# Folding x as its channel tiles come, with the mean and the scale applied after the fold

## The chip, the cores and the metric

The kernel runs on the 8 cores of one Trainium2 chip. Each core computes one of the 8 images of the batch, with the same program and the same weights, and no core talks to another. The metric is the device time of the slowest core, in microseconds. TensorE (PE in the profile) multiplies, VectorE (DVE), ScalarE (ACT) and GpSimd (POOL) do the elementwise work, and SyncE (SP) issues nearly all the DMAs.

## The reference

```
x = x + attention(group_norm(x))     # q, k, v, softmax, 12 heads of 64, projection
x = x + filter(group_norm(x))        # below; 768 channels, 32 x 32 pixels, 32 groups

filter: xf = rfft2(x)                            # per channel, ortho
        per block of 96 channels (8 blocks), complex:
          h = xf @ w1 + b1;  h = h * (|h| > 0.01);  y = h @ w2 + b2
        irfft2(y)
```

Group norm subtracts a group's mean and divides by its standard deviation. The forward transform is linear, and the mean touches only frequency zero.

## The kernel before

The work goes in four stages, each with its own block per engine: queries, keys and values (`qkv_stage`), attention (`attend_stage`), the output projection with the residual (`project_stage`), and the filter (`filter_stage`). Every fp32 operand of a matmul is split into a rounded part and a rest ("high" and "low"), so a product is three matmuls.

Each engine runs its own instructions strictly in the order of the code and waits on semaphores that the others raise. `act.wait_ge(q, n)` holds ScalarE, and all that stands behind it there, until `q` reaches `n`.

**Projection.** x has six channel tiles of 128 channels by 1024 pixels. There are 12 items: item s makes half (512 pixels) of channel tile s // 2. TensorE runs items 0 to 3 together, and from item 4 on one after the other, 18 matmuls each (six input tiles by three products). VectorE then adds bias and residual into `x1` (L1027) and takes the statistics (L1030). Items wait in a ring of five PSUM banks. After item 5 the first half of the channels (tiles 0 to 2) is complete: VectorE aggregates its statistics, two small batches of matmuls (L105) average them over the groups, ScalarE takes a square root (L143), and VectorE a reciprocal (`rstd`).

**Fold.** The 32 x 32 transform is done on four quarter images: sums and differences of the upper and lower half of the rows, then of the left and right half of each (`fold_step`, L865 to L873, six operations). In the first half VectorE normalises a tile (L1040) and folds it; GpSimd folds one of the three. Then TensorE transposes the folded image in eight pieces (`turn_tile`, L888, three transposes each) through two PSUM banks, ScalarE copies the rounded part out (`turned_high`, L894) and VectorE the rest (`turned_low`, L899). A piece can be transposed only when the piece two before it has been taken by `turned_low`. `TURNED` says after which input tile of which item a piece is transposed.

**Tables of the transform.** `df`, the forward transform, comes in four pieces through two staging buffers (`staged`, L967); ScalarE rounds each (L995), GpSimd makes its rest (L976, `d_lo`), and SP loads the third piece once the first rest is made, the fourth once the second is.

**Filter.** It runs twice, for the first and the second four blocks. For block j and step n the letters of the table `ORDER` are: F forward transform (L1224, PSUM `ps_f`, evicted by L1315 and L1399), A first weight (L1242), M mask (L1407, L1409), H split of the masked values (L1336, L1415), B second weight (L1260), I inverse (L1279), E unfolding into `x1`, T transposes of the second half's folded image, N normalising of the second half (L1391), G its group statistics, D splitting of the inverse's table. Small letters belong to the turn before. All engines walk the same list, each doing its own part of a letter. The second half is folded by GpSimd (L865 to L873 in `filter_stage`'s own block) while the first pass runs.

**SP in the filter.** It loads weights block by block (`load_w1`, `load_w2`). Its first load waits for `a_out`, which ScalarE sets to its starting value when it enters the filter stage, thus behind its last `turned_high`:

```
sp.wait_ge(a_out, after(k - 1, FI, 4 * j + 3))        # in load_w1
...
for q, n in ((f_hi, FI), (a_out, FI), ...): act.sem_inc(q, n)   # ScalarE, first lines of its block
```

## Time and profile before

| | us |
|---|---|
| median of 3 runs | 639.42 |
| lowest, highest | 638.25, 642.67 |
| the profiled execution | 638.07 |
| span of its slowest core (core 6) | 636.3 |
| spans of the eight cores | 627.8 to 636.3 |

The span runs from the first to the last instruction of a core; the execution's own time is 1.8 us more than the longest span. By the page TensorE is busy 95% of the span, VectorE 70%, ScalarE 61%, GpSimd 21%. A busy TensorE may still run at the lower of two clocks: the granted clock is printed as a share of the full one.

### The profile page before, as it was taken

What the parts mean: (1) busy time and instruction counts of PE and PEld (TensorE: products, weight loads), DVE (VectorE), ACT (ScalarE), POOL (GpSimd) and SP (SyncE); (2) the same over time, 40 slices, a digit from 0 to 9 for tenths busy, and PEclk for the clock granted to TensorE, in tenths of its full rate; (3) what the DMA queues carried; (4) which work ended last, traced back from release to release, by engine and by line L of the source; (5) the groups of instructions that cost most, each with busy time, mean ns of one, the idle gap of its engine ahead of it and who ended that gap; (6) DMA issues with size and microseconds to landing.
All of it is one profiled execution on the core that took longest, in us unless ns stands there. A gap on an engine that the chain in (4) does not pass through costs nothing.

```text
span 635.4 us, 8823 instructions; the slowest of 8 cores (627.8 to 636.3 us)
## 1 busy us (share of the span) xinstructions
PE 604.8 (95%) x3179; PEld 500.5 (79%) x3179; DVE 443.9 (70%) x646; ACT 385.0 (61%) x634; POOL 133.2 (21%) x141
## 2 busy tenths in 40 slices
PE   5999999999989999999999999999989888899996
PEld 4889999787877777776777777777768687899985
DVE  4854323544257888887888888875777779786775
ACT  2554321323358998887889898899701245855761
POOL 3100000000030033112213202020546049324015
PEclk8899999999999999999999999999999898899999
DMA  8277989573365684486386367100160071032002
GB/s 233 71 227 227 260 180 246 186 215 114 121 171 146 148 176 125 86 179 144 65 190 161 71 145 163 40 17 18 47 213 27 1 205 30 16 104 86 1 2 99
DMA packets 62018, 78.74 MB, mean 124 GB/s; under 512 B 10100, under 2 KB 44788, under 8 KB 61848
## 3 DMA queue, kind: packets, MB, share of 16 engines
q1 hardware_dynamic: 60104, 72.76, 43.5%
q0 software_dynamic: 1872, 5.43, 3.3%
q8 instruction: 25, 0.41, 0.3%
q14 instruction: 17, 0.14, 0.1%
HBM read 51.83 MB, written 26.29 MB: 123 GB/s over the span
## 4 chain that ended last, share of the span: by engine, by line
PE 78%; DVE 8%; ACT 5%; issue 3%; POOL 2%; DMA 2%; POOLq 0%; SPq 0%; ACTq 0%; DVEq 0%
PE a_ps L589 14%; PE a_ps L592 8%; PE a_ps_m L191 6%; PE a_ps L237 6%; PE a_ps L722 6%; PE a_ps L721 6%; PE a_ps L720 6%; PE a_ps L238 6%; PE f_ps_b L1260 4%; PE f_ps_i L1279 4%; PE f_ps_f L1224 3%; PE f_ps_a L1242 3%; PE p_ps L1059 2%; POOL p_wl L973 2%; ACT x L248 1%
## 5 line engine op out<-in xcount | busy, mean ns | idle before, releaser
L225 DVE TENSOR_REDUCE a_mx<-a_ps_m 128x1 fp32r<-128x1024 f32 x96 | 117.1, 1220 | 34.4 <-PE a_ps_m L191 34.1
L265 DVE TENSOR_TENSOR a_pl<-x,xt 128x1024 fp32r<-128x1024 f32 x96 | 117.4, 1223 | 16.2 <-ACT xt L256 16.1
L248 ACT ACTIVATE x<-a_ps 128x1024 f32<-128x1024 f32 x96 | 97.9, 1020 | 28.8 <-PE a_ps L238 24.6
L256 ACT ACTIVATE xt<-x 128x1024 fp32r<-128x1024 f32 x96 | 101.7, 1059 | 2.8
L589 PE MATMUL a_ps<-vd,xt 128*128 128x512 f32 x288 | 87.3, 391 | 0.0
L237 PE MATMUL a_ps<-a_q,a_k 128*128 128x512 f32 x192 | 76.4, 398 | 3.2 <-ACT x L248 1.6
L720 PE MATMUL a_ps<-xt,vd 128*128 128x512 f32 x192 | 75.4, 393 | 0.5 <-ACT x L283 0.5
L722 PE MATMUL a_ps<-a_pl,vd 128*128 128x512 f32 x192 | 75.7, 394 | 0.0
L721 PE MATMUL a_ps<-xt,vd 128*64 128x512 f32 x192 | 75.5, 393 | 0.0
L238 PE MATMUL a_ps<-a_q,a_k 128*128 128x512 f32 x192 | 75.3, 392 | 0.0
L589 PEld LDWEIGHTS a_ps<-vd,xt 128*128 128x128 f32 x288 | 53.9, 188 | 11.8 <-issue 0.3
L191 PE MATMUL a_ps_m<-a_k,a_q 128*128 128x512 f32 x192 | 60.2, 395 | 1.3 <-DVE a_mx L225 1.3
L479 ACT ACTIVATE x<-a_ps,q_bias 128x512 fp32r<-128x512 f32 x24 | 16.3, 688 | 62.8 <-PE a_ps L589 62.8
L589 PE MATMUL a_ps<-rb,xt 128*128 128x512 f32 x144 | 54.1, 389 | 0.0
L592 PE MATMUL a_ps<-xt,vd 128*128 128x256 f32 x288 | 51.9, 283 | 0.0
L565 DVE SCALAR_TENSOR_TENSOR x<-a_ps,q_bias,x 128x512 fp32r<-128x512 f32 x24 | 17.8, 750 | 47.3 <-ACT x L479 47.3
L722 PEld LDWEIGHTS a_ps<-a_pl,vd 128*128 128x128 f32 x192 | 36.0, 188 | 18.3
L237 PEld LDWEIGHTS a_ps<-a_q,a_k 128*128 128x128 f32 x192 | 36.0, 188 | 11.8 <-issue 2.2
L592 PEld LDWEIGHTS a_ps<-xt,vd 128*128 128x128 f32 x288 | 45.0, 192 | 0.2
L191 PEld LDWEIGHTS a_ps_m<-a_k,a_q 128*128 128x128 f32 x192 | 35.2, 188 | 11.1 <-issue 2.5
L720 PEld LDWEIGHTS a_ps<-xt,vd 128*128 128x128 f32 x192 | 36.0, 188 | 9.6 <-issue 0.7
L238 PEld LDWEIGHTS a_ps<-a_q,a_k 128*128 128x128 f32 x192 | 36.1, 188 | 8.0
(170 smaller groups left out, 1062.9 us busy)
## 6 DMA issues: line engine op xcount, KB each, us to landing
qk_scr<-x SPq DMA_DIRECT2D x24, 512.0 KB, 3.6
a_q<-qk_scr SPq DMA_DIRECT2D x36, 256.0 KB, 6.6
a_k<-qk_scr SPq DMA_DIRECT2D x36, 256.0 KB, 7.6
wp<-in_L_conv_w_qkv SPq DMA_DIRECT2D x8, 768.0 KB, 7.8
v_scr<-x SPq DMA_DIRECT2D x24, 256.0 KB, 5.3
vd<-v_scr SPq DMA_DIRECT2D x12, 512.0 KB, 9.3
w_scr<-xt POOLq DMA_DIRECT2D x8, 509.2 KB, 6.8
rb<-rec_scr SPq DMA_DIRECT2D x12, 256.0 KB, 3.9
```

The source lines that it names most:

```text
L191: mm = pe.matmul(att.ps_m[:, h], att.q1[:, r, c * P:(c + 1) * P], att.k1[:, r, h], start=True, stop=True)
L225: dve.reduce_max(att.mx[:, r, c:c + 1], att.ps_m[:, :], axis=AX.X).then_inc(att.max_read, 1)
L237: pe.matmul(att.ps_s[:, s % RS, h], att.k1[:, r, c * P:(c + 1) * P], att.q1[:, r, h], start=True, stop=False)
L238: mm = pe.matmul(att.ps_s[:, s % RS, h], att.k2[:, r, c * P:(c + 1) * P], att.q2[:, r, h], start=False, stop=True)
L248: act.activation(att.prob[:, s % RP, :], att.ps_s[:, s % RS, :], ACT.Exp, scale=1 / math.sqrt(D)).then_inc(att.exp_done, 1)
L256: act.activation(att.ph[:, s % RP, :], att.prob[:, s % RP, :], ACT.Copy).then_inc(att.hi_done, 1)
L265: dve.tensor_tensor(att.pl[:, w, :], att.prob[:, w, :], f(att.ph[:, w, :]), ALU.subtract).then_inc(att.lo_done, 1)
L589: mm = pe.matmul(ps[:, r, :], ww[:, w, t, m * P:(m + 1) * P], xx[:, t, a, :], start=first, stop=last)
L592: mm = pe.matmul(ps[:, r, 0:CW], xx[:, t, h, n:n + P], ww[:, w, t, :], start=first, stop=last)
L720: pe.matmul(ps_o[:, h], vo, ph[:, w, h], start=(c == 0), stop=False)
L721: pe.matmul(ps_o[0:D, h], vl, ph[:, w, h], start=False, stop=False)
L722: pe.matmul(ps_o[:, h], vo, pl[:, w, h], start=False, stop=(c == NT - 1)).then_inc(pv_done, 1)
```

## The change

The second half of the channels is kept in a buffer of its own (`second`), so that it need not wait for the first half's buffer. A tile of x is folded as soon as its two items are added, before the statistics are known. The mean is taken out afterwards, as four means from the one quarter that holds the plain sums (`centre`), and 1/sigma is applied where the forward transform is evicted, as a scale per channel of the block (`flt.rs`). For that, `rstd`, which lies as channel on partition by tile, is written to DRAM and read back as channel of the block by block (`respread_rstd`). Of the first half GpSimd folds tile 0 and VectorE tiles 1 and 2; of the second GpSimd folds all three, at the end of the projection. The quarter with the mean is transposed last (`T_TILES`). The inverse's table comes in three pieces through two buffers. The letter N is gone and G is spread out.

```diff
+def fold_halves(eng, flt, k, t, temps, last=None):
+    ch = k * QT + t
+    done = flt.fold_done[ch]
...
+    lo, hi = flt.x1[:, ch, 0:HALF], flt.x1[:, ch, HALF:N]
+    ops = (ALU.add, ALU.subtract)
+    def halves(n):
+        eng.tensor_tensor(temps[n % len(temps)], lo, hi, ops[n]).then_inc(done, 1)
+    def quarters(n):
+        v = row(temps[n % len(temps)])
+        for m, op in enumerate(ops):
+            eng.tensor_tensor(out(flt.quarter(k, t, 2 * n + m)), v[:, :, 0, :], v[:, :, 1, :], op).then_inc(done, 1)
...
+def centre(dve, flt, k):
+    if k == 0:
+        dve.wait_ge(flt.m4_done, 1)
+    for t in range(QT):
+        ch = k * QT + t
+        dve.wait_ge(flt.fold_done[ch], FOLDS)
+        q = flt.quarter(k, t, 0)
+        dve.tensor_scalar(q, q, flt.m4[:, ch:ch + 1], None, ALU.subtract).then_inc(flt.centred, 1)
...
+def respread_rstd(sp, flt, rs_scr, k, ready):
+    sp.wait_ge(ready, GroupStats.DONE)
+    cs = slice(k * QC, (k + 1) * QC)
+    sp.dma_start(rs_scr[cs].rearrange("(t p) -> p t", p=P), flt.rstd[:, k * QT:(k + 1) * QT], allow_slow_non_contiguous=True).then_inc(flt.rs_stored, 16)
+    sp.wait_ge(flt.rs_stored, 16 * (k + 1))
+    sp.dma_start(flt.rs[:, k * QB:(k + 1) * QB], rs_scr[cs].rearrange("(j b) -> b j", b=BS), allow_slow_non_contiguous=True).then_inc(flt.rs_loaded, 16)
+T_TILES = (2, 3, 4, 5, 6, 7, 0, 1)
...
-        TURNED = {(ITEMS - 2, 3): (0,), (ITEMS - 2, 4): (1,), (ITEMS - 1, 0): (2,), (ITEMS - 1, 1): (3,), (ITEMS - 1, 2): (4,),
-                  (ITEMS - 1, 3): (5, 6), (ITEMS - 1, 4): (7,)}
+        TURNED = {(8, 0): 0, (8, 3): 1, (9, 0): 2, (9, 3): 3, (10, 0): 4, (10, 2): 5, (10, 4): 6, (11, 0): 7}
...
-            for n, (p, t) in enumerate(D_TILES):
-                pool.wait_ge(d_hi, n + 1)
-                pool.tensor_tensor(df[:, 1, p, t, :], stage(n), f(df[:, 0, p, t, :]), ALU.subtract).then_inc(d_lo, 1)
-            pool.wait_ge(norm_done, 1)
-            fold_step(pool, xs, ev, QT - 1, flt.fold_done[QT - 1], 0)
+            pool.wait_ge(wl_done, EARLY + len(PIECES))
+            for k, t in ((0, 0), (1, 0), (1, 1), (1, 2)):
+                pool.wait_ge(add_done, 2 * (k * QT + t) + 2)
+                if (k, t) == (1, 0):
+                    for n, (p, d) in enumerate(D_TILES):
+                        pool.wait_ge(d_hi, n + 1)
+                        pool.tensor_tensor(df[:, 1, p, d, :], stage(n), f(df[:, 0, p, d, :]), ALU.subtract).then_inc(d_lo, 1)
+                    pool.wait_ge(ol_done, 2 * CT)
+                fold_halves(pool, flt, k, t, flt.pool_temp, {QT: 0, QT + 1: QT, QT + 2: QT + 1}.get(k * QT + t))
...
             for s in range(ITEMS):
                 m, h = divmod(s, 2)
-                if s == ITEMS - 2:
-                    for n in range(2):
-                        turned_low(dve, flt, ps_t, 0, n)
+                for t in range(CT):
+                    if (s, t) in TURNED:
+                        turned_low(dve, flt, ps_t, 0, TURNED[s, t])
                 dve.wait_ge(mm_done, s + 1)
...
-                    for n, t in enumerate((QT - 1, *range(QT - 1))):
-                        dve.tensor_scalar(xs[:, t, :], x1[:, t, :], mean[:, t:t + 1], rstd[:, t:t + 1],
-                                          ALU.subtract, ALU.mult).then_inc(norm_done, 1)
...
+                if s in (3, 5):
+                    dve.wait_ge(wl_done, EARLY + len(PIECES))
+                    fold_halves(dve, flt, 0, m, flt.dve_temp, m - 1 if m == 2 else None)
+                if s == G0:
                     group.vector_3(dve)
+                    four_means(dve, flt, 0, group.dve_ready)
+                if s == G0 + 1:
                     group.vector_5(dve)
+                    centre(dve, flt, 0)
+                if s == G0 + 2:
                     group.vector_7(dve)
...
-                    if (s, t) == (G0, QT):
+                    if (s, t) == (G0, CT - 1):
                         group.tensor_2(pe)
-                    if (s, t) == (G0 + 1, 2):
+                    if (s, t) == (G0 + 1, CT - 1):
                         group.tensor_4(pe)
...
             load_w1(0, 0)
             load_w1(0, 1)
             load_w2(0, 0)
+            respread_rstd(sp, flt, rs_scr, 0, flt.first_ready)
             sp.wait_ge(flt.p_mm_done, PROJECT_ITEMS)
...
+                    act.wait_ge(flt.rs_loaded, 16 * (k + 1))
                 act.activation(xf[:, j % 2, 0, 2 * par:2 * par + 2, at:at + cols],
-                               ps_f[0:BS, i % 2, 0:2 * cols].rearrange("p (r n) -> p r n", r=2), ACT.Copy).then_inc(f_hi, 1)
+                               ps_f[0:BS, i % 2, 0:2 * cols].rearrange("p (r n) -> p r n", r=2), ACT.Copy,
+                               scale=flt.rs[:, k * QB + j:k * QB + j + 1]).then_inc(f_hi, 1)
...
             pool.wait_ge(flt.p_mm_done, PROJECT_ITEMS)
+            pool.wait_ge(flt.fold_done[CT - 1], FOLDS)
...
-                for t in range(QT if k + 1 < TURNS else 0):
-                    pool.wait_ge(norm_done, k * QT + t + 1)
-                    fold_step(pool, xs, ev, t, fold_done[t], FOLDS * (k + 1))
```

In `ORDER` the first turn begins `F0.0 F0.1 i2.0 F0.2 F0.3 e2.0 i2.1 e2.1 A0.0 F1.0 G1.0 F1.1 A0.1 G2.0 M0.0` in place of `G1.0 F0.0 F0.1 G2.0 i2.0 G3.0 F0.2 F0.3 e2.0 i2.1 e2.1 A0.0 G4.0 G5.0 G6.0 F1.0 G7.0 F1.1 N0.0 A0.1 M0.0`, and `B1.4 D0.0 H2.1` becomes `B1.4 D0.1 H2.1`, with D0.0 moved ahead to F3.2.

On GpSimd, from the last rests of the projection's weights (`p_wl`) on, there stood before the four rests of `df` (`vd`) and one fold (`wp`):

```order
L973 TENSOR_TENSOR p_wl<-wp,p_wh 128x512 [waits p_wh_done] x4
L976 TENSOR_TENSOR vd<-p_staged,vd 128x544 [waits p_d_hi] x4
L865 TENSOR_TENSOR wp<-wp 128x512 [waits p_norm_done]
L866 TENSOR_TENSOR wp<-wp 128x512
L870 TENSOR_TENSOR wp<-wp 128x256 [waits fold_done2]
```

Now a fold of tile 0 stands there first, and the rests of `df` behind it:

```order
L1024 TENSOR_TENSOR p_wl<-wp,p_wh 128x512 [waits p_wh_done] x4
L874 TENSOR_TENSOR wp<-x 128x512 [waits p_add_done,p_wl_done]
L879 TENSOR_TENSOR wp<-wp 128x256 [waits fold_done0]
L879 TENSOR_TENSOR wp<-wp 128x256
L874 TENSOR_TENSOR wp<-x 128x512 [waits fold_done0]
L879 TENSOR_TENSOR wp<-wp 128x256 [waits fold_done0]
L879 TENSOR_TENSOR wp<-wp 128x256
L1031 TENSOR_TENSOR vd<-p_staged,vd 128x544 [waits p_d_hi,p_add_done]
L1031 TENSOR_TENSOR vd<-p_staged,vd 128x544 [waits p_d_hi] x3
L874 TENSOR_TENSOR wp<-x 128x512 [waits fold_done0,p_ol_done]
```

The first rest of `df` has a second wait now, for the added items (eight of them, by the diff), and the second half's folds follow it.

On ScalarE the order at the end of the projection is the same in both kernels: the four roundings of `df`, the square root with its table load, then the eight `turned_high`. As it stands now:

```order
L1050 ACTIVATE vd<-p_staged 128x544 [waits p_d_loaded0]
L1050 ACTIVATE vd<-p_staged 128x544 [waits p_d_loaded1]
L1050 ACTIVATE vd<-p_staged 128x544 [waits p_d_loaded0]
L1050 ACTIVATE vd<-p_staged 128x544 [waits p_d_loaded1]
L143 ACT_TABLE_LOAD
L143 ACTIVATE small<-small 128x3 [waits p_dve_ready]
```

Nothing moved among these; what they wait for did.

On SP, at the entry of the filter stage, the weights' loads stood in a row before:

```order
L1160 DMA f_w<-w_scr 96x2x288 [waits f_a_out,p_ol_done]
L1161 DMA f_b<-in_L_conv_b 96x2
L1160 DMA f_w<-w_scr 96x2x288 [waits f_a_out]
L1161 DMA f_b<-in_L_conv_b 96x2
L1167 DMA f_w<-w_scr 96x2x384 [waits f_b_mm]
L1167 DMA f_w<-w_scr 1x2x384
L1160 DMA f_w<-w_scr 96x2x288 [waits f_a_out,p_d_lo,p_mm_done]
```

Now the two DMAs of `rstd` stand behind the first six:

```order
L1212 DMA f_w<-w_scr 96x2x288 [waits f_a_out,p_ol_done]
L1213 DMA f_b<-in_L_conv_b 96x2
L1212 DMA f_w<-w_scr 96x2x288 [waits f_a_out]
L1213 DMA f_b<-in_L_conv_b 96x2
L1219 DMA f_w<-w_scr 96x2x384 [waits f_b_mm]
L1219 DMA f_w<-w_scr 1x2x384
L921 DMA rs_scr<-rstd 128x3x1 [waits p_dve_ready]
L923 DMA rs<-rs_scr 96x4x1 [waits rs_stored]
L1212 DMA f_w<-w_scr 96x2x288 [waits f_a_out,p_d_lo,p_mm_done]
```

The second of them waits for the first to land, and both stand behind the wait for `a_out`.

## Rows read from the trace of the kernel before

**Rows 1.** Busy time by stretch: filter's first pass, then most of its second.
```profile
core 6: us, PE busy (x) PEld busy (x) DVE busy (x) ACT busy (x) POOL busy (x), PEclk, DMA share, GB/s
508.90:573.60 64.70, 58.01 (x411) 55.42 (x412) 51.65 (x108) 37.73 (x95) 33.44 (x26) 0.89 0.32 88
573.60:608.00 34.40, 34.35 (x275) 33.27 (x274) 24.99 (x58) 23.31 (x60) 5.57 (x4) 1.00 0.10 39
```

**Rows 2.** TensorE alone by stretch: length, busy (x), granted clock, DMA share, GB/s.
```profile
498.50:500.80 2.30, 0.00 (x0) 1.00 0.00 0
501.80:505.00 3.20, 3.20 (x12) 0.51 0.00 0
...
552.90:559.30 6.40, 6.40 (x32) 0.50 0.31 78
```

**Rows 3.** VectorE's mask L1409: count, ns min/median/max, first and last start.
```profile
L1409 DVE SCALAR_TENSOR_TENSOR f_hf<-f_sq,f_hf x16: 720/722/1701, 520.2 to 614.6; 96x544 f32<-96x544 f32 x16
```

**Rows 4.** Same columns: GpSimd folding a tile; VectorE folding beside it, then alone.
```profile
483.50:491.00 7.50, 7.13 (x6) 1.00 0.00 0
...
484.20:491.10 6.90, 6.80 (x8) 1.00 0.00 0
491.90:494.80 2.90, 2.83 (x7) 1.00 0.00 0
```

**Rows 5.** The projection: pieces of the chain, and matmuls by stretch.
```profile
465.29 8.51 PE p_ps L1059 x36
...
476.80 0.94 PE p_ps_g L105 x7
...
482.00:494.00 12.00, 12.00 (x54) 9.89 (x55) 1.00 0.00 0
```

**Rows 6.** Timeline of GpSimd and ScalarE at the pieces of `df`.
```profile
470.28 2.68 POOL L976 TENSOR_TENSOR vd<-p_staged,vd 128x544 fp32r<-128x544 f32 x2 [5.04 <-ACT vd L995]
...
476.03 0.66 ACT L995 ACTIVATE vd<-p_staged 128x544 fp32r<-128x544 f32 x1 [0.94 <-DMA p_staged<-in_df]
476.70 1.28 ACT L143 ACT_TABLE_LOAD   x1
```

**Rows 7.** SP's wait ahead of the filter's first load; ScalarE and SP there.
```profile
SPq L1157 <- ACTq L1301: 34.6, 1, 34.6
...
507.79 0.49 ACT L894 ACTIVATE xt<-p_ps_t 128x384 fp32r<-128x384 f32 x1 [0.57 <-PE p_ps_t L888]
...
507.96 0.62 SPq L1160 DMA_DIRECT2D f_w<-w_scr  x1
```

**Rows 8.** DMAs: issuer, count, KB each, us from issue to landing (median).
```profile
den_t<-den_scr SPq DMA_DIRECT2D x12, 4.0 KB, 1.6
...
f_b<-in_L_conv_b SPq DMA_DIRECT2D x8, 0.8 KB, 2.7
...
bp<-in_L_conv_b_proj SPq DMA_DIRECT2D x1, 3.0 KB, 11.7
```

**Rows 9.** Timeline: the filter's first four F, and the eviction of the first.
```profile
508.93 1.74 PE L1224 MATMUL f_ps_f<-vd,xt 128*96 128x288 f32 x12 [0.47 <-DVE xt L899]
...
512.12 1.73 PE L1224 MATMUL f_ps_f<-vd,xt 128*96 128x288 f32 x12
...
510.00 0.41 ACT L1315 ACTIVATE f_xf<-f_ps_f 96x288 fp32r<-96x288 f32 x1 [1.72 <-PE f_ps_f L1224]
```

**Rows 10.** Pieces of the chain in the second pass, all at full clock.
```profile
573.75 1.51 PE f_ps_f L1224 x12
575.26 2.15 PE f_ps_i L1279 x15
...
586.32 1.50 PE f_ps_a L1242 x12
...
593.74 1.32 PE f_ps_b L1260 x12
```

**Rows 11.** Timeline of TensorE: B2.0 of the first and of the second pass.
```profile
552.35 1.21 PE L1260 MATMUL f_ps_b<-f_w,f_hh 97*128 97x192 f32 x6 [1.72 <-issue]
...
609.08 0.89 PE L1260 MATMUL f_ps_b<-f_w,f_hh 97*128 97x192 f32 x6 [0.46 <-issue]
```

More of the change, by code:

```diff
@@ L152 @@
 ITEMS_STORED = 2 * 2 * CT + 3 * NT
+DF_COLS = 2 * 2 * QTILES * 2 * FQ
 HB = 3
@@ L856 @@
 WCOLS = 2 * FW
-def fold_step(eng, xs, ev, t, done, base):
+def fold_halves(eng, flt, k, t, temps, last=None):
+    ch = k * QT + t
+    done = flt.fold_done[ch]
     row = lambda ap: ap.rearrange("p (h s w) -> p h s w", s=2, w=W // 2)
     out = lambda ap: ap.rearrange("p (h w) -> p h w", w=W // 2)
-    lo, hi = xs[:, t, 0:HALF], xs[:, t, HALF:N]
-    eng.tensor_tensor(ev[:, t, :], lo, hi, ALU.add).then_inc(done, 1)
-    eng.tensor_tensor(hi, lo, hi, ALU.subtract).then_inc(done, 1)
-    eng.wait_ge(done, base + 2)
-    e, o = row(ev[:, t, :]), row(hi)
-    for k, op in enumerate((ALU.add, ALU.subtract)):
-        eng.tensor_tensor(out(xs[:, t, k * QUAD:(k + 1) * QUAD]), e[:, :, 0, :], e[:, :, 1, :], op).then_inc(done, 1)
-    eng.wait_ge(done, base + 4)
-    for k, op in enumerate((ALU.add, ALU.subtract)):
-        eng.tensor_tensor(out(ev[:, t, k * QUAD:(k + 1) * QUAD]), o[:, :, 0, :], o[:, :, 1, :], op).then_inc(done, 1)
+    lo, hi = flt.x1[:, ch, 0:HALF], flt.x1[:, ch, HALF:N]
[6 more added lines that the diff above has]
+            eng.tensor_tensor(out(flt.quarter(k, t, 2 * n + m)), v[:, :, 0, :], v[:, :, 1, :], op).then_inc(done, 1)
+    if last is not None:
+        eng.wait_ge(flt.fold_done[last], FOLDS)
+    halves(0)
+    if len(temps) == 2:
+        halves(1)
+        eng.wait_ge(done, 2)
+        quarters(0)
+        quarters(1)
+    else:
+        eng.wait_ge(done, 1)
+        quarters(0)
+        eng.wait_ge(done, 3)
+        halves(1)
+        eng.wait_ge(done, 4)
+        quarters(1)
@@ L917, in project_stage @@
     o_raw, rb, wp = mem.o_raw, mem.rb, mem.wp
-    x1, xs, ev, mv, mean, rstd, small = flt.x1, flt.xs, flt.ev, flt.mv, flt.mean, flt.rstd, flt.small
+    x1, mv, mean, rstd, small = flt.x1, flt.mv, flt.mean, flt.rstd, flt.small
     with ExitStack() as ctx:
@@ L1086, in _, with filter_stage @@
                         mm.then_inc(mm_done, 1)
-                    for n in TURNED.get((s, t), ()):
-                        turn_tile(pe, flt, ident, ps_t, 0, n)
-def filter_stage(nc, block, sem, mem, att, ident, same, df, di_in, b1, w_scr, flt, out):
+                    if (s, t) in TURNED:
+                        turn_tile(pe, flt, ident, ps_t, 0, TURNED[s, t])
+def filter_stage(nc, block, sem, mem, att, ident, same, df, di_in, b1, w_scr, rs_scr, flt, out):
     TURNS = 2
@@ L1184, in _ @@
             load_w2(0, QB - 1)
-            sp.dma_start(raw, di_in).then_inc(c_loaded, 16)
+            for n in range(2):
+                load_inverse(n)
+            respread_rstd(sp, flt, rs_scr, 1, group.dve_ready)
             for k in range(TURNS):
@@ L1384, in _ @@
                 dve.sem_inc(q, n)
-            def norm(k, t):
-                if t == 0:
-                    dve.wait_ge(group.dve_ready, group.DONE)
-                    dve.wait_ge(t_mm, after(k - 1, TI, TI - 1))
-                ch = k * QT + t
-                dve.tensor_scalar(xs[:, t, :], x1[:, ch, :], flt.mean[:, ch:ch + 1], flt.rstd[:, ch:ch + 1],
-                                  ALU.subtract, ALU.mult).then_inc(norm_done, 1)
             def forward(k, j, n):
@@ L1459, in _ @@
                     unfold(k, j, n)
-                if what == "N" and k + 1 < TURNS:
-                    norm(k + 1, n)
                 if what == "T" and k + 1 < TURNS:
@@ L1530, in build @@
         mem.bn, flt.parts = sb("bn", [P, CT, 2, 6]), sb("p_parts", [P, QT, 2], F32R)
-        flt.fold_done = [sem(f"fold_done{t}") for t in range(QT)]
+        flt.fold_done = [sem(f"fold_done{t}") for t in range(CT)]
+        flt.first_ready, flt.m4_done, flt.centred = sem("p_dve_ready"), sem("m4_done"), sem("centred")
+        flt.rs_stored, flt.rs_loaded = sem("rs_stored"), sem("rs_loaded")
+        flt.m4, flt.rs = sb("m4", [P, CT]), sb("rs", [BS, NBLK])
         flt.p_mm_done, flt.p_add_done, flt.d_lo = sem("p_mm_done"), sem("p_add_done"), sem("p_d_lo")
@@ L1577, in build @@
                               den_t, rec_t, rec_scr, att, flt)
-            filter_stage(nc, block, sem, mem, att, ident, same, df, di_in, b1, w_scr, flt, out.rearrange("c h w -> c (h w)"))
+            filter_stage(nc, block, sem, mem, att, ident, same, df, di_in, b1, w_scr, rs_scr, flt, out.rearrange("c h w -> c (h w)"))
 def constants():
```

134 lines of the change are left out of this document (78 added, 56 removed).

## The prediction

> **What bounds the kernel now.** First the stretches of the two filter passes, side by side [rows 1]. In the second pass TensorE is busy 34.35 of 34.4 us at a clock of 1.00: that is what the pass costs when TensorE alone sets it. In the first pass it is busy 58.0 of 64.7 us at a mean clock of 0.89, so 6.7 us are idle and more is lost to half clock. GpSimd works 33 of these 64.7 us against 5.6 of 34.4 in the second, most of it folding. Next the line of the mask on VectorE: the same instruction takes 0.72 us in the median and up to 1.70, and its first use is at 520.2, in the first pass [rows 3]. A VectorE fold shows the same: 2.83 us of work alone, 6.80 beside GpSimd's fold of 7.13 [rows 4]. So operations of VectorE that read two SBUF operands stretch by about 2.4 while GpSimd folds, and TensorE waits for them. After a wait there is a second price: after the idle 498.5 to 500.8 TensorE ran 3.2 us at half clock (1.2 of 2.4 GHz), after the wait before 552.35 6.4 us [rows 2, 11]; half of such a stretch is lost, 1.6 to 3.2 us. Last the projection: the 2.3 us idle at 498.5 are the transposes waiting for `turned_low`, which VectorE does late because it normalises and folds first.
>
> So there are two things to win: VectorE's late fold at the end of the projection, and the disturbed first pass. I go through the three stretches the change touches. What lies before item 4 and after the first F of the second pass is left as it is, since only addresses change there, and the evictions with a scale have the same length of row to write (nothing to 0.05 us on engines with slack [rows 1]).
>
> **Projection, from item 4 to the first F.** Before: 465.29 [rows 5] to 508.93 [rows 9], 43.6 us. After, step by step.
> - GpSimd folds tile 0 from 465.3 on, 7.1 to 7.3 us [rows 4], to 472.6. VectorE, through with item 3 at about 468.4, folds tile 1 beside it: 4.2 us at the slow rate do 0.62 of the fold, the rest takes 1.1 us alone, end 473.7. Then items 4 and 5 with their statistics, 1.4 us more than the 3.0 from the end of item 5's matmuls (465.29 + 8.51) to the small matmuls in the trace [rows 5]: 478.0.
> - TensorE paces 53 intervals in 12.0 us [rows 5], 4.1 us for an item. It stands at the small matmuls, now behind five sixths of item 6, at 477.0 and waits 1.0. These and the second batch cost 1.5 together as before (0.94 for one [rows 5]). VectorE's fold of tile 2 alone (2.9), item 6 and the mean's small operations end at 483.2, so the second batch waits 0.4. Item 7 ends at 484.7 and is added at 485.6. Up to here nothing is lost or won.
> - Now the new wait. The rests of `df` stand behind eight added items. GpSimd makes two of them by 488.3 (1.34 each [rows 6]). The fourth piece landed and was rounded on ScalarE 3.07 us after the second rest in the trace (470.28 + 2.68 to 476.03 [rows 6]), so 491.4 now; 0.66 rounding, 1.28 table load [rows 6], the root 0.2: 493.6. Only then comes `turned_high` of the first transposed piece (0.49 [rows 7]), then VectorE's `turned_low` (0.55): 494.8. TensorE has two banks for pieces; it reaches the third piece after the first sixth of item 9, at 484.7 + 4.1 + 0.7 (two pieces) + 0.7 = 490.2, and waits **4.6 us**. VectorE stands in `turned_low` too, ahead of item 8's add, but the five banks cover that.
> - What is left is 13.8 us (five sixths of item 9, items 10 and 11, six pieces of 0.36), and about 2.0 for half clock after the wait (1.6 to 3.2 [rows 2]). First F at 510.5: **+1.6 us**. The late wait of before is gone, a longer one stands in its place. If the fourth load takes 1 us less, it is 1 us less. `centre`, three small operations, falls in VectorE's own wait there; without that cover it would cost under 1 us.
>
> **From the first F to the third.** Before 3.2 us (508.93 to 512.12 [rows 9]). ScalarE evicts the first F now behind `rs_loaded`. SP's first weight load waited 34.6 us for ScalarE's entry in the stage and went out 0.2 us after the last `turned_high` began [rows 7]. In the new order this one is transposed behind the first sixth of item 11, 3.4 us before the first F; SP so starts 3.0 us before it. Six loads go ahead of `rstd`, 0.62 each [rows 7], with gaps 3.9: the store goes out 0.9 us after the first F starts. Store and load of 384 single elements each are not in the trace. Nearest below is 1.6 a piece (128 rows [rows 8]), 3.2 for both; nearest in shape is 2.7 (96 rows of two elements [rows 8]), 5.4 for both; far above 11.7 (768 single elements [rows 8]). I take 4.9, near the row of the same shape. So `rs` lands 5.8 us after the first F, the eviction and the subtraction need about 1.1 (copy 0.41 [rows 9]), and the third F starts at 6.9, **+3.7 us**. TensorE idles about 5 us.
>
> The Trainium skill (SBUF — State Buffer, The DMA setup-cost knee) puts a fixed 2 µs or so on every DMA; two of them would be 4.0 in place of 4.9, an estimate from that page, and the sum 0.9 us lower. The rows here give 1.6 to 2.7 for small ones, which agrees.
>
> **From the third F to the second pass.** Before 512.12 to 573.75 [rows 9, 10], 61.6 us. After: 14 F at 0.755 (1.51 for two), 16 A at 0.75, 20 B at 0.66, 4 I at 2.15 [rows 10], eight pieces at 0.33, two small batches 1.5: 48.4 us at full clock. To this: half clock after the wait for `rs`, 2.0; small gaps as in the second pass, 1.3; the wait ahead of B2.0. That one stays: in the trace it is 1.72 us with GpSimd's folds long over, while the second pass has 0.46 at the same place without D [rows 11], and the list still puts a D in front of H2.1, which B2.0 needs. 1.7, and 2.5 for the clock behind it (0 to 3.2 [rows 2]). Sum 55.9, **−5.7 us**. GpSimd's last fold, 7.2 us from the last add, and two memsets lie beside the wait for `rs`, so they hardly touch VectorE's masks; without that cover the first mask pair would pay about 2 us. The other moves cost nothing as long as this pass lasts: SP's second trip of `rstd` stands ahead of weights that only the second pass needs, and the inverse table's third piece, loaded once the first is split, is needed behind B2.0; late by more than the few us between, it would hold the first I. Bounds: 50.5 (no wait at B2.0, little half clock) to 60.
>
> **Sum.** +1.6 + 3.7 − 5.7 = −0.4 us on an execution of 638.07, whose span is 636.3; on the median of 639.42 that is **639.0 us**, no change. Its own range: the bounds of the pass move it by −5.4 to +4.1, the two waits by −2.7 to +2; not all at one end, 632 to 645.
>
> **Rivals.**
> - *A new wait does not stand.* If ScalarE's entry or the loads come earlier, `rs` lands before the first eviction and the third F starts after 2.1 instead of 6.9, without half clock: 4.8 + 2.0 = 6.8 less, 632.2. If the pieces of `df` come early, 4.6 + 2.0 = 6.6 less, 632.4. Both: 625.6. Against: both follow from the order on one engine, and SP's 34.6 us wait is in the trace [rows 7]. For: times of DMAs and of VectorE's fold could shift the first by some us.
> - *The round trip of `rstd` is long.* The 768 single elements of `bp` took 11.7 us [rows 8], behind a large load. Two such trips are 23.4 in place of 4.9, 657.5; halfway, 648. It decides from 11.7 us for both on, where the sum passes +6.4: slower.
>
> The Trainium skill (DMA: Bandwidth & Descriptors, Rules for kernel authors) says that a last dimension that is not contiguous becomes one descriptor per element, and both trips have that shape. The 11.7 us are the only row that could bear it out, and the large load ahead speaks against reading them so.
> - *The first pass is not freed.* If its waits come from its own chain (ScalarE's order, H behind D), it keeps 61.6 us and only the new waits are seen: +5.3, and up to +7 with half clock, 645. For it: the longest wait there has no fold beside it [rows 11]. Against: rows 3 and 4.
>
> **How the numbers follow.** About 1% (6.4 us) is what a measurement of this kernel can tell from no change. Forecast 0.47; one wait gone 0.17, both 0.08; long trip 0.13; first pass not freed 0.15. Faster by over 1% (under 633.0): most of one wait gone, all of both gone, a tenth of the forecast: 0.24. Slower (over 645.8): two thirds of the long trip, a third of the pass not freed, a bit of the forecast: 0.16. The rest, 0.60, within 1%. The range 630 to 647 leaves out both waits gone and the longer half of the long trips, 0.15.
>
> **What would show it.** Right: TensorE idle 3 to 6 us ahead of the third transposed piece in item 9, put down to `turned_low`; idle 4 to 6 us between the second and third F with ScalarE waiting for a DMA; the mask's line near 0.72 us throughout; third F to second pass in 52 to 59 us. Wrong: the third piece going through without a wait (the table of `df` came earlier than counted), `rs` landed before the first F ends, or masks still at 1.7 us because GpSimd's folds reach into them.

## The result, and the profile after

The changed kernel takes 661.28 us (median of 4 runs, 659.91 to 663.52) against 639.02 (638.25 to 642.67) for the kernel before on the same chip: a ratio of 1.0332, 95% interval 1.0297 to 1.0368. It is 22 us slower, and the forecast of no change was wrong. The rival that came true is the long round trip of `rstd`. In some runs of the kernels below the cores of one die ran at a lower granted clock and the kernel took longer; every time, ratio and profile given here is of the other runs.

The slowest core of the profiled execution of after is core 0, with a span of 660.2 us; its rows follow. First the stretches that answer to [rows 1]: first F to third F, to the first inverse, to the second pass, and most of that pass.

```profile
core 0: us, PE busy (x) PEld busy (x) DVE busy (x) ACT busy (x) POOL busy (x), PEclk, DMA share, GB/s
506.49:524.68 18.19, 1.67 (x13) 1.43 (x12) 2.01 (x4) 0.86 (x2) 7.36 (x8) 0.67 0.32 60
524.68:572.89 48.21, 37.92 (x284) 36.50 (x285) 28.87 (x74) 30.04 (x71) 5.97 (x3) 0.89 0.30 55
572.89:597.40 24.51, 24.51 (x114) 22.90 (x115) 13.40 (x33) 7.79 (x24) 5.35 (x3) 0.55 0.25 69
597.40:632.00 34.60, 34.55 (x275) 33.38 (x274) 25.97 (x58) 24.70 (x60) 5.15 (x3) 1.00 0.11 39
```

The second pass is what it was. The first has three marks: 18.2 us with TensorE busy for 1.7; then 10 us idle in 48; then 24.5 us of work without a gap at a clock of 0.55. TensorE's timeline names the waits: the third transposed piece, the first F, the third F, B2.0 (which answers to [rows 11]) and the first inverse.

```profile
490.08 0.90 PE L940 MATMUL p_ps_t<-ident,wp 128*128 128x128 f32 x3 [4.25 <-DVE xt L951]
...
506.49 1.67 PE L1286 MATMUL f_ps_f<-vd,xt 128*96 128x288 f32 x12
...
524.68 1.75 PE L1286 MATMUL f_ps_f<-vd,xt 128*96 128x288 f32 x6 [16.52 <-DVE f_xf L1457]
...
561.69 0.89 PE L1322 MATMUL f_ps_b<-f_w,f_hh 97*128 97x192 f32 x6 [1.71 <-issue]
...
572.89 2.34 PE L1341 MATMUL f_ps_i<-f_di,f_y 128*128 128x256 f32 x8 [7.61 <-DVE f_y L1484]
```

Behind the long ones stand DMAs, as ScalarE's timeline says (what came last before each is in the brackets):

```profile
523.51 0.86 ACT L1378 ACTIVATE f_xf<-f_ps_f,rs 96x288 fp32r<-96x288 f32 x2 [19.76 <-DMA rs<-rs_scr]
...
570.07 0.84 ACT L1424 ACTIVATE f_di<-f_late 128x768 fp32r<-128x768 f32 x1 [7.07 <-DMA f_late<-in_di]
```

SP's timeline has the two trips. It issues the load (L923) as soon as the store (L921) is complete.

```profile
503.42 0.62 SPq L1212 DMA_DIRECT2D f_w<-w_scr  x1
...
507.24 0.39 SPq L921 DMA_DIRECT2D rs_scr<-rstd  x1
517.37 0.34 SPq L923 DMA_DIRECT2D rs<-rs_scr  x1
...
541.36 0.38 SPq L921 DMA_DIRECT2D rs_scr<-rstd  x1
550.33 0.34 SPq L923 DMA_DIRECT2D rs<-rs_scr  x1
...
556.88 2.12 SPq L1224 DMA_DIRECT2D f_late<-in_di  x1
```

The stores take 10.1 and 9.0 us (over the eight cores 8.4 to 16.0 for the first and 8.5 to 12.6 for the second), the first load about 6.0 (517.37 to the eviction at 523.51). Two views show what the DMA engines did meanwhile: the packets from 541 to 543 us, and the second trip by stretch.

```profile
DMA packets 400, 0.00 MB, mean 1 GB/s; under 512 B 400, under 2 KB 400, under 8 KB 400
```
```profile
543.00:550.30 7.30, 7.30 (x62) 7.08 (x61) 6.19 (x17) 5.75 (x16) 0.00 (x0) 1.00 0.00 0
550.30:561.00 10.70, 9.13 (x73) 8.38 (x72) 8.91 (x21) 9.38 (x23) 4.16 (x2) 1.00 0.10 3
561.00:570.00 9.00, 3.60 (x30) 3.46 (x30) 2.95 (x6) 1.18 (x4) 0.01 (x1) 0.86 0.52 117
```

The store of 384 elements shows as 400 packets, all moved within 2 us. Then nothing moves for 7 us (SP has nothing else out), and the store still isn't complete. From the issue of the load at 550.3 to 561 all queues together move 3 GB/s, though two weight loads of 216 KB are waiting too. Only then does the third piece of the inverse table come through.

What the change was to free is freed. The mask answers to [rows 3], 0.72 us throughout, where one took 1.70:

```profile
L1468 DVE SCALAR_TENSOR_TENSOR f_hf<-f_sq,f_hf x16: 720/721/724, 533.5 to 638.6; 96x544 f32<-96x544 f32 x16
```

One core isn't enough for what follows. The table gives the median of the eight cores, lowest and highest in brackets, read from TensorE's timeline of each: first stats matmul to first F, to third F, to the first inverse, to the first F of the second pass.

| kernel | to first F | to third F | to first inverse | to second pass | time, us |
|---|---|---|---|---|---|
| before | 32.0 (30.8-32.1) | 3.2 (3.2-3.2) | 46.0 (43.9-46.3) | 15.1 (14.8-15.3) | 639.0 |
| after | 32.7 (31.8-32.9) | 18.9 (15.3-22.2) | 45.3 (41.8-48.2) | 17.7 (14.7-24.8) | 661.3 |
| e1_pe_spread | 32.1 (31.9-33.4) | 2.6 (2.6-2.6) | 40.1 (39.7-40.2) | 14.6 (14.6-22.4) | 639.4 |
| e2_third_early | 32.6 (31.6-32.9) | 18.0 (13.9-21.7) | 42.0 (41.1-51.6) | 14.8 (14.7-15.3) | 659.9 |
| e6_trip_first | 31.9 (31.4-32.8) | 9.7 (4.1-10.7) | 47.7 (44.9-50.2) | 14.7 (14.6-15.0) | 650.2 |
| e4_shapes | 31.8 (31.5-32.3) | 11.9 (11.2-13.1) | 46.7 (44.2-49.5) | 14.8 (14.7-22.3) | 652.0 (one run) |
| e12_second_off | 31.8 (31.5-32.9) | 21.6 (14.2-24.4) | 41.5 (41.2-41.7) | 14.8 (14.6-22.4) | 658.5 |
| e13_first_off | 32.4 (32.1-33.2) | 2.6 (2.6-2.6) | 42.9 (40.6-45.2) | 19.3 (14.6-22.2) | 641.7 |
| e14_before_store | 32.1 (30.8-33.7) | 3.2 (3.2-3.2) | 45.8 (43.9-46.7) | 15.0 (14.8-15.3) | 640.8 |
| e7_h_first | 32.3 (32.0-33.4) | 2.6 (2.6-2.6) | 38.7 (38.6-38.7) | 20.9 (14.7-22.4) | 639.4 |
| e10_before_h | 32.0 (30.8-32.1) | 3.2 (3.2-3.2) | 43.8 (42.3-45.3) | 21.6 (20.4-22.3) | 643.0 |
| e8_rests_early | 27.9 (27.9-31.8) | 2.6 (2.6-2.6) | 40.5 (39.6-41.5) | 14.8 (14.6-15.4) | 632.0 |
| e9_all | 27.9 (27.5-29.4) | 2.6 (2.6-2.6) | 38.6 (38.6-38.7) | 22.4 (14.7-23.9) | 638.7 |
| e11_pieces_early | 27.9 (27.5-30.2) | 2.6 (2.6-2.6) | 37.3 (37.2-38.7) | 14.6 (14.6-14.6) | 629.3 |

In after the eight cores fall into two groups. On cores 0, 2, 4 and 6 the third piece of the inverse table takes 10.5 to 13.2 us, TensorE waits 3.4 to 7.6 us before the first inverse, and from there to the second pass it takes 20.2 to 24.8 us. On the other four the piece takes 3.4 to 4.5 us, nobody waits for it, and that stretch is 14.7 to 15.1 us.

### The profile page after: what moved, and what is told of

It is laid out like the page before. It is cut to its first block, busy times and chain, and to the rows that moved or that the text cites. A ratio compares the mean times of both kernels' runs of the same rounds, so it can differ in the third digit from the quotient of the medians.

```text
span 659.2 us, 8848 instructions; the slowest of 8 cores (650.9 to 660.2 us)
## 1 busy us (share of the span) xinstructions
PE 612.1 (93%) x3179; PEld 508.7 (77%) x3179; DVE 434.3 (66%) x648; ACT 387.4 (59%) x634; POOL 128.4 (19%) x141
## 3 DMA queue, kind: packets, MB, share of 16 engines
q1 hardware_dynamic: 61992, 72.76, 41.5%
## 4 chain that ended last, share of the span: by engine, by line
PE 77%; DMA 7%; ACT 5%; DVE 3%; issue 3%; POOL 3%; SPq 1%; POOLq 0%; ACTq 0%; DVEq 0%
PE a_ps L594 14%; PE a_ps L597 8%; PE a_ps_m L193 6%; PE a_ps L239 6%; PE a_ps L727 6%; PE a_ps L726 6%; PE a_ps L725 6%; PE a_ps L240 6%; PE f_ps_i L1341 4%; PE p_ps L1111 4%; PE f_ps_b L1322 3%; PE f_ps_f L1286 3%; PE f_ps_a L1304 3%; DMA f_late<-in_di 2%; POOL p_wl L1024 2%
## 5 line engine op out<-in xcount | busy, mean ns | idle before, releaser
L594 PE MATMUL a_ps<-vd,xt 128*128 128x512 f32 x216 | 66.6, 397 | 0.0
L594 PEld LDWEIGHTS a_ps<-vd,xt 128*128 128x128 f32 x216 | 41.1, 192 | 9.2 <-issue 0.3
L1286 PE MATMUL f_ps_f<-vd,xt 128*96 128x288 f32 (+1 forms) x192 | 29.5, 301 | 16.0 <-DVE f_xf L1457 16.0
L725 PEld LDWEIGHTS a_ps<-xt,vd 128*128 128x128 f32 x192 | 36.0, 188 | 9.7 <-issue 0.7
L597 PE MATMUL a_ps<-xt,rb 128*128 128x256 f32 x144 | 40.7, 283 | 0.0
```

What stands on the lines that cost most here:

```text
L594: mm = pe.matmul(ps[:, r, :], ww[:, w, t, m * P:(m + 1) * P], xx[t][a], start=first, stop=last)
L597: mm = pe.matmul(ps[:, r, 0:CW], xx[t][h][:, n:n + P], ww[:, w, t, :], start=first, stop=last)
L725: pe.matmul(ps_o[:, h], vo, ph[:, w, h], start=(c == 0), stop=False)
```

## The experiments

**Without the trips (e1_pe_spread).** Both halves of `rstd` are put in block order by TensorE.

```diff
-    sp.dma_start(rs_scr[cs]..., flt.rstd[...]); wait; sp.dma_start(flt.rs[...], rs_scr[cs]...)
+    for j in range(QB):
+        for b in range(0, BS, 32):
+            t, p = divmod(j * BS + b, P)
+            pe.matmul(ps[b:b + 32, 256 + j:257 + j], ident[:, p:p + 32], flt.rstd[:, k * QT + t:k * QT + t + 1], ...)
+    act.activation(flt.rs[:, k * QB:(k + 1) * QB], ps[0:BS, 256:256 + QB], ACT.Copy)
```

> The kernel after, with rstd put in block order by TensorE (twelve matmuls of one column with slices of the identity, one ScalarE eviction) for both halves; neither the store nor the load of rstd is left. Theory A (the round trip of rstd, 10.1 + 6.0 us, is what stands between first and third F, and nothing else there is late): first to third F falls from 18.2 to 3 to 4 us. On the inverse table's third piece two theories differ. A1 (it is late because its issue waits for the first piece's rest on GpSimd, which stands behind D0.0 in the order, and because the transfer takes 13 us): TensorE still waits 5 to 8 us for it, so 661.3 - 14.7 = 645 to 648. A2 (it is late because the second store of rstd holds SP for 9 us and its elements lie in the queue): the transfer takes at most 7 us, the wait and some 8 us of half clock go too, and the time is 630 to 637. Rival R (third F waits for something else that only ends at the same time, such as the weight loads): first to third F stays above 10 us and the time above 652.

Measured: 639.39 us, ratio to before 1.0008 (0.9972 to 1.0043). First to third F is 2.6 us on every core, so rival R falls. The third piece's transfer takes 3.4 to 4.0 us and nobody waits for it: A2's mechanism. Yet A2's time of 630 to 637 is missed. From the first stats matmul to the second pass six cores take 89 to 91 us, where before took 95.8, but two take 97 and 98, and the slowest core is the time. These two are taken up below (e7_h_first).

**The third piece alone (e2_third_early).** It goes into VectorE's fold buffers, so that its load needn't wait.

```diff
-                if n >= 2:
-                    sp.wait_ge(c_lo, n - 1)
-                sp.dma_start(raw[:, n % 2, :, :], di_in[:, 3 * n:3 * n + 3, :])
+                sp.dma_start(raw[:, n, :, :] if n < 2 else third, di_in[:, 3 * n:3 * n + 3, :])   # right behind each other
```

> The kernel after, with the inverse table's third piece loaded right behind the first two, into the temporaries of VectorE's folds (free by then), so that it waits for no rest of the first piece. Theory A: the wait of 7.6 us at the third piece goes, and with it most of the half clock behind it; third F to the second pass falls from 72.8 to 56 to 62 us, first to third F stays at 18 us, and the time is 648 to 652. Rival (the half clock of that stretch comes from something else, or three pieces at once are slow for all): the wait goes or moves to the first piece, but the stretch stays above 66 us and the time above 655.

Measured: 659.89, ratio 1.0307 (1.0252 to 1.0363). The wait for the piece is gone and the end of the pass is 14.6 to 15.3 us on all cores, as expected of the stretch; the time isn't. Two cores take 51 us to the first inverse without any wait for the table. On core 5 SP's second store is out from 547.1 to 564.8, and within that ScalarE stops three times. `remote` means that the profile finds no engine of the core that ended the wait:

```profile
558.86 0.48 ACT L1389 ACTIVATE f_hf<-f_ps_a,f_b 96x272 f32<-96x272 f32 x1 [3.41 <-remote]
...
561.53 0.47 ACT L1377 ACTIVATE f_xf<-f_ps_f,rs 96x256 fp32r<-96x256 f32 x1 [1.50 <-remote]
...
564.93 0.86 ACT L1389 ACTIVATE f_hf<-f_ps_a,f_b 96x272 f32<-96x272 f32 x2 [2.94 <-remote]
```

So the late piece was one face of the second trip, not the whole of it.

**The first trip ahead of the weights (e6_trip_first).**

```diff
             sp.wait_ge(att.ol_done, PROJECT_ITEMS)
+            respread_rstd(sp, flt, rs_scr, 0, flt.first_ready)
             load_w1(0, 0)
             load_w1(0, 1)
             load_w2(0, 0)
-            respread_rstd(sp, flt, rs_scr, 0, flt.first_ready)
```

> The kernel after, with the first store and load of rstd put ahead of SP's first weight loads, so that SP doesn't reach them only after ScalarE's entry into the filter stage. VectorE's reciprocal is done at 492.0 us of the trace, 15 us ahead of the store's issue now. Theory A with a trip that is long by itself (9 to 10 us store, 6 us load, wherever it stands): the store is issued at 492, rs has landed at 508 to 509, first to third F falls from 18.2 to 3 to 5 us, and the time is 645 to 649. Theory A with a trip that is long because it is queued behind six weight loads: the store takes under 5 us here and the load under 3; same time. Rival R (the wait of third F isn't the trip): first to third F stays above 10 us.

Measured: 650.2, ratio 1.0163 (1.0069 to 1.0256). Core 2's trips on SP:

```profile
491.38 0.38 SPq L921 DMA_DIRECT2D rs_scr<-rstd  x1
499.70 0.34 SPq L923 DMA_DIRECT2D rs<-rs_scr  x1
...
530.83 0.38 SPq L921 DMA_DIRECT2D rs_scr<-rstd  x1
548.79 0.34 SPq L923 DMA_DIRECT2D rs<-rs_scr  x1
```

With no weights ahead of it the first store still takes 8.3 us (8.2 to 17.6 over the cores), so it is long by itself; the second takes 18.0. But the expected 3 to 5 us to the third F came true on one core in eight. The load, issued at 499.70, landed 14.2 us later: now the six weight loads come in beside it. So the trip's length isn't a constant: 22.5 us here from the store's issue to the load's landing, 16.1 in after.

**Fewer pieces (e4_shapes).**

```diff
+    kept = rs_scr[cs].rearrange("(p t) -> p t", p=P) if k == 0 else rs_scr[cs].rearrange("(t p) -> p t", p=P)
+    taken = rs_scr[cs].rearrange("(j b) -> b j", b=BS) if k == 0 else rs_scr[cs].rearrange("(b j) -> b j", b=BS)
```

> The kernel after, with other shapes of the two trips of rstd; the scale factors arrive in another order, so the normalisation of this kernel is not the reference's. First half: stored as 128 runs of 12 bytes, loaded as 384 elements of 4 bytes. Second half: stored as 384 elements, loaded as 96 runs of 16 bytes. Theory A3 (the cost goes with the number of pieces): first store 10.1 to 3 to 5 us, first load stays near 6.0; second store stays near 9, its load falls from 6 or more to 2 to 3 us. Rival (each trip costs this much whatever its shape, or waits behind other transfers): first store stays at 9 to 10 us, second load at 5 us or more.

SP on core 0 (here L923 is the store, L925 the load):

```profile
508.84 0.39 SPq L923 DMA_DIRECT2D rs_scr<-rstd  x1
512.20 0.34 SPq L925 DMA_DIRECT2D rs<-rs_scr  x1
536.05 0.38 SPq L923 DMA_DIRECT2D rs_scr<-rstd  x1
545.47 0.33 SPq L925 DMA_DIRECT2D rs<-rs_scr  x1
```

The store in 128 runs of 12 bytes takes 3.4 us (3.4 to 6.2 over the cores), the one in 384 elements 9.4 (8 to 18). So A3 holds for the store. This kernel leaves out the right order of the scale factors, so only its waits are compared: first to third F falls to 11.9 us, where after has 18.9. For the loads it stays open: with the same data the landings of the two shapes lie between 3.0 and 6.0 us without telling them apart.

**One trip at a time (e12_second_off, e13_first_off).** The edit of e1_pe_spread for one half only.

> The kernel after with the second half's rstd alone put in block order by TensorE; the first half keeps its store and load. In the kernel after, third F to first inverse takes 42 to 48 us and first inverse to second pass 15 to 25; without both trips they take 40.1 and 14.6 (22 on two cores). Theory E (the second trip does this: its elements dribble for some 10 us with every later transfer behind them, the inverse table's third piece among them, and ScalarE stands for 1 to 8 us while the store is out): first to third F stays at 15 to 22 us, third F to first inverse is 39 to 42 us on every core (the half clock after the long wait is in it), ScalarE's stops of over 1 us are gone; time 646 to 652. Rival (the stretch is slow because of the first trip's late weights and the half clock behind its long wait): third F to first inverse stays at 44 or more, time 655 or more.

> The kernel after with the first half's rstd alone put in block order by TensorE; the second half keeps its store and load. Theory E: first to third F is 2.6 us; third F to first inverse is 44 to 50 us on most cores, with stops of ScalarE of 1 to 8 us, or the third piece is waited for; time 644 to 652. Rival: third F to first inverse as without both trips, 40 to 41 us, time 638 to 641.

Measured: 658.5 (ratio 1.0269, 1.0196 to 1.0341) with the first trip alone, and 641.69 (1.0051, 1.0015 to 1.0086) with the second alone. Against e1_pe_spread the first costs 19 us and the second 2; together 21, where after lies 22 above e1_pe_spread. Without the second trip the stretch to the first inverse is 41.2 to 41.7 us on every core, as theory E says; the time of 646 to 652 was missed because from first to third F it took up to 24.4 us, where I had set 22 as the most, and one core lost 8 us to half clock besides. With the second alone, theory E's 44 to 50 us and its time of 644 to 652 were too much: the stretch takes 40.6 to 45.2. Seven cores wait 0.8 to 3.1 us for the third piece, two see ScalarE stop for 3.0 and 3.6, and five then lose 5 to 8 us to half clock.

**A store that nobody waits for (e14_before_store).** The kernel before, with one DMA more.

```diff
             sp.dma_start(raw, di_in).then_inc(c_loaded, 16)
+            sp.wait_ge(group.dve_ready, GroupStats.DONE)
+            sp.dma_start(flt.rs_scr[0:QC].rearrange("(t p) -> p t", p=P), flt.rstd[:, QT:CT], ...)
```

> The kernel before with one DMA added and nothing that waits for it until the end: behind the inverse table's load SP stores the second half's rstd as 384 elements of 4 bytes, as the kernel after does. Theory F (a store of single elements that is out holds back the engines' instruction loads, so that ScalarE stops even though nothing waits for the data): stops of ScalarE of over 1 us with no local cause in the first pass on several cores, third F to first inverse 48 to 54 us where it takes 44 to 46, time 642 to 650. Rival (what costs time in the kernel after is SP's wait and what is queued behind it, not the store): no such stop, 638 to 641.

Measured: 640.75, ratio 1.0014 (0.9983 to 1.0044): theory F falls. ScalarE has no `remote` stop on any core; its longest gap in the pass, 1.1 to 1.9 us at one place of the order, stands there without the store too (1.1 to 2.0 us in before and e10_before_h). But the weight load that SP issues next takes 10.3 to 17.0 us on the eight cores, where before has 2.9 to 4.4. The DMA view of core 3 at that load, and under it that of core 6 of the kernel before at the same load:

```profile
f_w<-w_scr SPq DMA_DIRECT2D x1, 216.0 KB, 10.3
```
```profile
f_w<-w_scr SPq DMA_DIRECT2D x1, 216.0 KB, 3.0
```

The inverse table's load, issued 0.5 us ahead of the store, is long as well: 9.8 to 23.2 us, where before has 6.5 to 8.5. On core 3, with table, store and weights all out, no packet moves from 525 to 527 us:

```profile
DMA packets 0, 0.00 MB, mean 0 GB/s; under 512 B 0, under 2 KB 0, under 8 KB 0
```

So a store of single elements holds back the transfers around it even when SP doesn't wait. Here these are the table, which is needed much later, and weights for the second pass, so it costs nothing.

**Where the freed time goes (e7_h_first, e10_before_h).** In e1_pe_spread TensorE waits before B2.0, as before and after. Core 6, TensorE's, VectorE's and GpSimd's timelines:

```profile
547.38 0.89 PE L1334 MATMUL f_ps_b<-f_w,f_hh 97*128 97x192 f32 x6 [1.73 <-issue]
...
545.38 1.90 DVE L1491 TENSOR_TENSOR f_hh<-f_hf,f_hh 96x544 fp32r<-96x544 f32 x1 [0.92 <-ACT f_hh L1415]
...
544.88 1.82 POOL L1568 TENSOR_TENSOR f_di<-f_late,f_di 128x768 fp32r<-128x768 f32 x1 [2.35 <-ACT f_di L1439]
```

VectorE's rest of H2.1 takes 0.72 us elsewhere. Here it ends at 547.28, 0.58 after GpSimd's rest of the table is over (546.70): by this it stood still until then. Of TensorE's 1.73 us that explains 1.18 (1.90 against 0.72). The Trainium skill (SBUF — State Buffer, SBUF: two separate sides) says that the two engines share a port pair that is locked for a whole instruction, the later one waiting; this trace agrees, with 1.90 against 0.72 us. The edit puts H2.1 ahead of that piece of the table:

```diff
-            B1.4 D0.1 H2.1 A3.1 T0.0 T0.1 A3.2 B2.0 D0.2
+            B1.4 H2.1 D0.1 A3.1 T0.0 T0.1 A3.2 B2.0 D0.2
```

> The kernel of e1_pe_spread with two entries of the order exchanged: the hidden layer's last rounding H2.1 ahead of the inverse table's second piece D0.1 on ScalarE. In e1_pe_spread B2.0 waits 1.73 us: VectorE's rest of H2.1, begun at 545.38 while GpSimd's rest of the table (544.88 to 546.70) runs, takes 1.90 us where it takes 0.72 elsewhere, and the clock falls to half behind that wait, for 4 us on six cores and for 20 us on two (first inverse to second pass 14.6 us on six, 22.2 and 22.4 on two), so that the slowest core sets 639.8 us. Theory C (VectorE stands still until GpSimd's operation is over, and this wait is what the clock falls behind): VectorE's rest takes 0.7 us, the wait falls under 0.6 us, third F to first inverse falls from 40.1 to 36 to 38.5 us, first inverse to second pass is 14.6 to 15 us on all cores, and the time is 626 to 634. Rival (the clock falls whatever stands there, or the wait moves to the weights or to B1.4's eviction): the wait stays over 1 us, or the clock still falls on some cores, and the time is 637 to 641.

> The kernel before, with H2.1 put ahead of D0.0 on ScalarE in its order; nothing else is changed. In the trace of before VectorE's rest of H2.1 takes 1.90 us beside GpSimd's rest (549.84 to 551.66) and B2.0 waits 1.72 us. Theory C: the wait falls under 0.6 us and the time by 1.2 to 4 us, to 635 to 638. Rival (as in e7_h_first): no change.

Measured: 639.40 (0.9986, 0.9955 to 1.0018) and, in the kernel before, 643.02 (1.0041, 1.0005 to 1.0077). Half of theory C holds: VectorE's rest is 0.72, B2.0 no longer waits, the first inverse comes 1.0 to 1.6 us earlier on the eight cores. But now the first inverse itself waits, for GpSimd's third rest, as core 3 shows on TensorE and GpSimd (the profile names VectorE, which was through at 552.9; GpSimd's rest ends at 553.64):

```profile
553.74 3.75 PE L1354 MATMUL f_ps_i<-f_di,f_y 128*128 128x256 f32 x15 [1.90 <-DVE f_y L1501]
...
551.29 2.35 POOL L1568 TENSOR_TENSOR f_di<-f_late,f_di 128x768 fp32r<-128x768 f32 x1 [1.29 <-ACT f_di L1439]
```

Behind it the clock falls, on seven of eight cores for most of the inverse:

```profile
554.00:557.00 3.00, 3.00 (x14) 2.55 (x14) 2.75 (x7) 0.77 (x2) 0.00 (x0) 0.54 0.72 188
557.00:560.00 3.00, 3.00 (x16) 3.00 (x15) 0.40 (x2) 0.33 (x1) 0.00 (x0) 0.50 0.04 14
560.00:565.00 5.00, 5.00 (x22) 4.55 (x22) 2.43 (x5) 1.14 (x3) 1.78 (x1) 0.50 0.20 60
565.00:570.00 5.00, 5.00 (x26) 5.00 (x25) 3.10 (x8) 3.02 (x10) 0.56 (x1) 0.50 0.00 0
570.00:573.00 3.00, 3.00 (x20) 2.64 (x20) 1.54 (x6) 0.53 (x2) 1.21 (x1) 0.79 0.47 175
```

So a wait of the same size cost more in the new place: some 16 us at half clock (0.50, which is 1.2 of 2.4 GHz), 5 to 8 us lost on the seven cores. In the kernel before it is the same: 2.2 us won up to the first inverse, 6.5 lost behind it.

**The rests of `df` early (e8_rests_early, e9_all).** GpSimd makes them before it waits for item 7's add, not behind it.

```diff
-                pool.wait_ge(add_done, 2 * (k * QT + t) + 2)
                 if (k, t) == (1, 0):
                     for n, (p, d) in enumerate(D_TILES):
                         ...
+                pool.wait_ge(add_done, 2 * (k * QT + t) + 2)
```

> The kernel of e1_pe_spread with GpSimd's rests of the forward table put behind its fold of the first channel tile at once, no longer behind the eighth added item. Theory D (the 4 us wait of TensorE at the third transposed piece comes from that wait of GpSimd and of SP and ScalarE behind it): the wait is gone or under 1 us, the half clock behind it is shorter, and from the stats matmul to the first F it takes 26 to 29 us, not 32; time 633 to 637 (where two cores lose 8 us to half clock later, as in e1_pe_spread). Rival (GpSimd's fold beside VectorE's ends too late, or the square root waits for statistics): the wait stays above 2.5 us and the stretch above 30.5 us.

> The kernel of e1_pe_spread with both edits, H2.1 ahead of D0.1 and the rests early. Theories C and D together: stats matmul to first F 26 to 29 us, third F to first inverse 36 to 38.5, then 14.6 to 15 on all cores: 621 to 629 us. Rivals: as for the two edits alone, 633 or more.

Measured: 632.0 (0.9873, 0.9804 to 0.9943), 1 us under the expected range, and 638.65 (0.9947, 0.9911 to 0.9984). Theory D holds: the wait at the third piece is gone on every core and the projection takes 27.9 us on most cores, 4.2 less than in e1_pe_spread. The sum of both edits fails as e7_h_first does: the clock falls in the inverse.

**No wait left (e11_pieces_early).** e8_rests_early with the third piece early and its three roundings moved to places where GpSimd's rests meet no H2.1 and are over long before the first inverse.

```diff
-  ... H0.1 A1.1 ... A1.3 M1.0 ... M2.1 D0.0 F3.2 ... B1.4 D0.1 H2.1 ... B2.0 D0.2 A3.3
+  ... H0.1 D0.0 A1.1 ... A1.3 D0.1 M1.0 ... M2.1 D0.2 F3.2 ... B1.4 H2.1 ... B2.0 A3.3
```

> The kernel of e8_rests_early with the inverse table's third piece loaded right behind the first two (into the temporaries of VectorE's folds) and ScalarE's three roundings of it earlier in the order: D0.0 behind H0.1, D0.1 behind A1.3, D0.2 where D0.0 was, so that GpSimd's rests are over long before the first inverse and none runs beside H2.1's. Theory G (the clock falls behind a wait of TensorE of 1.7 us or more, at B2.0 in e8_rests_early and at the first inverse in e7_h_first and e9_all, and does not fall where no such wait stands): neither wait is over 1 us, third F to first inverse is 36 to 38.5 us and first inverse to second pass 14.6 to 15.5 on all cores; time 626 to 632. Rival (the clock falls in the inverse whenever the first pass before it ran without a stop): 20 to 22 us from first inverse to second pass on most cores, 637 to 641.

Measured: 629.33, ratio to before 0.9843 (0.9806 to 0.9880), the lowest of all, though its interval overlaps with that of e8_rests_early. The pass on core 0, in two stretches:

```profile
504.00:541.00 37.00, 34.65 (x305) 32.65 (x304) 25.33 (x68) 25.22 (x60) 13.53 (x11) 1.00 0.39 107
541.00:556.00 15.00, 15.00 (x126) 14.43 (x125) 13.04 (x31) 11.08 (x31) 1.79 (x1) 1.00 0.29 76
```

Full clock throughout, 14.6 us for the end of the pass on all eight cores; the rival falls. On core 0 TensorE's longest wait between first F and second pass is 0.91 us, and from the third F on no core has a wait over 1 us. Two cores take 38.7 us to the first inverse, 0.2 over theory G's bound.

## Why the prediction was wrong, step by step

- *What bounds the kernel* was read rightly: without GpSimd's folds no mask is stretched, and without the trips the pass from third F to second pass takes 54.7 us (40.1 + 14.6 on six cores of e1_pe_spread), 55.9 predicted.
- *Projection*: +1.6 predicted, +0.7 in the table's medians. The new wait stands where it was put, 4.25 us for 4.6, and e8_rests_early shows its cause.
- *First F to third F*: SP starts 3.1 us before the first F (3.0 predicted) and issues the store 0.75 us after its start (0.9). The step that failed is the next one, "I take 4.9" for store and load: they took 16.1 (10.1 + 6.0). With it the stretch was 18.2 us, not 6.9: of the miss of 22 us this is half. I took the row whose layout looked alike, a load of 96 rows of two elements, for a store of 384 separate elements to memory: neither the number of pieces nor the direction was the same. The 11.7 us of `bp` [rows 8], which has elements in such a number, were set aside because of a large load ahead; e6_trip_first shows that the store needs no load ahead to be long.
- *Third F to second pass*: 72.8 us on core 0 (56.4 to 72.8 over the cores), 55.9 predicted. Its terms of work add up to 48.5 us, not the 48.4 written, which changes nothing. Failed is the sentence that SP's second trip and the third piece "cost nothing". The trip was taken as a wait of SP alone; it also holds back what is behind it in the queue, and in kernels that have it ScalarE stops on some cores. The price of a late piece was named (it would hold the first I), but not that the half clock behind it would cost more than the wait: some 10 us (24.5 for 14.6) behind a wait of 7.6.
- *B2.0*: 1.7 predicted, 1.71 measured. It was put down to the D in front of H2.1; the runs show that the D on GpSimd does most of it, through VectorE (1.18 us of 1.73), and that "GpSimd's folds long over" left out GpSimd's rests.
- *The rivals*: "the round trip is long" gave 648 at halfway and 657.5 at its far end; with the 16.1 us measured its sum would be 650.2. The time is 661.3, as the price of the second trip wasn't in it. The Trainium skill's rule cited there (DMA: Bandwidth & Descriptors, Rules for kernel authors), one descriptor for each element of such a dimension, is borne out by the 400 packets of one store. The Trainium skill's figure of about 2 us for a small DMA (SBUF — State Buffer, The DMA setup-cost knee) differs from the 9 to 10 us measured for this store, and the measurement decides.

What stays open: why the store is complete only 7 to 17 us after its last packet, whether the other cores' traffic at the same time has a part in it, and what stops ScalarE. From the third F to the second pass the `remote` stops of over 1 us occur only in kernels that have the second trip (after, e2, e4, e6, e13), and on no core of the others, but a store alone (e14) makes none. The DMA view shows loads of instructions, and a late one would look like this; that is argued, not shown, and while ScalarE stands on cores 4 and 5 of e2 the trace has no such load.
